# Outer taps of a grouped convolution taken apart, and weight quarters formed in other steps

**Trace summary.** How to read it: one execution, slowest core, us unless ns; L and a number is a source line. 1 busy time by engine, 2 the same in 40 slices (tenths; PEclk the granted TensorE clock), 3 DMA queues, 4 the chain that set the end, 5 groups by cost and what they waited for, 6 DMA issues and landing times.

```text
span 1743.9 us, 21989 instructions
## 1 busy us (share of the span) xinstructions
PE 1721.3 (99%) x8666; PEld 1460.0 (84%) x8666; DVE 986.6 (57%) x1260; ACT 671.4 (38%) x846; POOL 36.2 (2%) x70
## 2 busy tenths in 40 slices
PE   8999979999999999999999999999999999999998
PEld 6788868888888899999999888888888888888887
DVE  7756756664444578777675544455455554464443
ACT  6766556663222466555561221132233211121110
POOL 0001110000000000000000000000000000000000
PEclk9999989999999999999999999999999999999999
DMA  7869767665675667766665666568677898887764
GB/s 229 254 193 330 273 214 248 216 224 172 230 239 196 209 232 264 272 253 239 249 240 207 211 242 223 191 199 268 215 227 226 274 334 307 302 321 258 242 240 159
DMA packets 180143, 419.48 MB, mean 241 GB/s; under 512 B 50692, under 2 KB 90212, under 8 KB 175400
## 3 DMA queue, kind: packets, MB, share of 16 engines
q1 hardware_dynamic: 169960, 381.22, 64.4%
q0 software_dynamic: 9216, 33.56, 5.2%
q10 hardware_dynamic: 864, 3.29, 0.5%
HBM read 271.97 MB, written 146.03 MB: 240 GB/s over the span
## 4 chain that ended last, share of the span: by engine, by line
PE 92%; DMA 4%; DVE 3%; issue 1%; SPq 0%; POOL 0%; ACT 0%; DVEq 0%; ACTq 0%
PE acc L1439 67%; PE cps L1315 16%; PE acc L1346 3%; PE cps L1362 3%; DMA g<-in_L_ffn_kernel 2%; DMA T<-g 1%; PE acc L1394 1%; PE cps L1379 1%; DMA g<-in_L_ffn_lora_A 1%; DVE x_q L955 0%; PE cps L1372 0%; DMA b_raw<-shared_B 0%; DMA mixed_B<-b_raw 0%; DVE g L1024 0%; POOL g L677 0%
## 5 line engine op out<-in xcount | busy, mean ns | idle before, releaser
L1439 PE MATMUL acc<-w_hi,y_t 128*128 128x512 f32 x3584 | 995.1, 391 | 0.0
L1439 PEld LDWEIGHTS acc<-w_hi,y_t 128*128 128x128 f32 x3584 | 666.3, 188 | 136.1 <-issue 2.7
L1439 PE MATMUL acc<-w_lo,y_t 128*128 128x512 f32 x1792 | 553.7, 390 | 0.0
L1439 PEld LDWEIGHTS acc<-w_lo,y_t 128*128 128x128 f32 x1792 | 337.0, 188 | 71.5
L696 ACT COPY x_q<-x_raw 32x512 f32<-32x512 f32 x248 | 268.9, 1084 | 17.3 <-DVE x_lo L961 13.1
L1072 DVE TENSOR_TENSOR g<-acc,g 128x1024 f32<-128x1024 f32 x96 | 117.2, 1222 | 201.7 <-PE acc L1346 114.6
L1315 PE MATMUL cps<-cw_hi,x_hi 128*128 128x384 f32 (+2 forms) x768 | 228.9, 298 | 0.7 <-DVE x_lo L1131 0.7
L1315 PE MATMUL cps<-cw_lo,x_hi 128*128 128x384 f32 (+2 forms) x768 | 228.9, 298 | 0.0
L1315 PE MATMUL cps<-cw_hi,x_lo 128*128 128x384 f32 (+2 forms) x768 | 228.4, 297 | 0.0
L735 ACT CAST y_t<-g 128x1024 fp32r<-128x1024 f32 x95 | 100.3, 1055 | 328.0 <-PE acc L1439 299.1
L1032 DVE TENSOR_TENSOR y_t<-g,y_t 128x1024 fp32r<-128x1024 f32 x95 | 116.0, 1221 | 103.6 <-ACT y_t L735 103.4
(11 more groups left out here) (121 smaller groups left out, 945.3 us busy)
## 6 DMA issues: line engine op xcount, KB each, us to landing
g<-A SPq DMA_DIRECT2D x80, 512.0 KB, 4.9
g<-U SPq DMA_DIRECT2D x80, 512.0 KB, 6.4
A<-g SPq DMA_DIRECT2D x64, 512.0 KB, 4.7
g<-in_x SPq DMA_DIRECT2D x64, 512.0 KB, 6.4
out<-g SPq DMA_DIRECT2D x64, 512.0 KB, 3.5
x_raw<-in_x SPq DMA_DIRECT2D x31, 1024.0 KB, 5.3
U<-g SPq DMA_DIRECT2D x48, 512.0 KB, 3.7
g<-in_L_ffn_kernel POOLq DMA_DIRECT2D x32, 512.0 KB, 8.6
```

Source lines behind the costliest of these rows:

```text
L1439: ins = T.matmul(acc[:, b, m, :], y_buf[b][:, c, part, :], wt[:, k % SLOTS, m * 512:(m + 1) * 512], start=(c == 0 and part == 0 and wt is ...
```

**Starting point.**

- time, median of 3 runs: 1747.46 us (1746.62 to 1748.48)
- the profiled execution: 1745.75 us
- its span: 1743.9 us
- TensorE matmuls (PE), busy: 1721.3 us (99%), 8666 of them
- VectorE (DVE), busy: 986.6 us (57%)
- ScalarE (ACT), busy: 671.4 us (38%)
- DMA: 419.48 MB, 241 GB/s on average
- chain of waits, by engine: PE 92%, DMA 4%, DVE 3%
- chain of waits, by line: product L1439 67%, convolution L1315 16%

**Task.**

```
conv: x (32, 128, 2048), weight (128, 32, 9), 4 groups, stride 1, padding 4
  y = conv(x) + (cond @ c_weight.T)[:, :, None] + bias[None, :, None]
ffn on y seen as (8 samples, 1024 rows, 2048 wide), W (2048, 2048):
  A_eff = sum_n gate[b, n] lora_A[n]        B_eff = sum_n gate[b, n] lora_B[n]
  f = y @ W + ffn_bias + (y @ A_eff.T) @ B_eff.T + (y @ A_shared.T) @ B_shared.T
out = x + f
```

**Patch.** In 28 of the 32 convolutions (`v` not 0, 1, 16, 17) and three of their four groups, the two outer blocks of 128 columns (blocks 5 and 0) are no longer multiplied with `x_hi` inside the group's bank. One matmul of 256 columns an outer block, with the high and the low part of the weights side by side (`cw_both`), writes to a half of an `acc` bank; VectorE adds the two parts afterwards to the ends of `y_conv`, in two more instructions a group. The third group is evacuated last. TensorE waits for the free `acc` bank ahead of the first such pair, and for the first group's evacuation ahead of the third. The steps in which the chunks of W's quarters are formed change (`FORM_AT`), and in a step they come ahead of `copy_mixed_B`. In the preamble the buffers `mixed`, one transposition's place, and one wait ahead of a store change.

```diff
--- before.py
+++ after.py
@@ -43,13 +43,15 @@
 AX_PHASES = (0, 1, 3, 4)
 EARLY_SPLIT = {5: 0, 8: 1, 11: 2}
 STAGE_AT = {2: (0,), 3: (1,), 4: (2, 3), 6: (4,), 9: (5,), 12: (6,)}
-FORM_AT = {2: ((0, 0), (0, 1)), 3: ((1, 0), (1, 1)), 4: ((2, 0), (2, 1)), 5: ((3, 0),), 6: ((3, 1), (4, 0))} | {
-    u: ((u // 2 + 1, u % 2),) for u in range(9, 14)} | {7: ((4, 1),), 8: ((5, 0),)}
+FORM_AT = {u: ((j, 0), (j, 1)) for u, j in ((2, 0), (3, 1), (4, 2), (12, 6), (13, 7))} | {
+    u: (((u + 1) // 2, (u + 1) % 2),) for u in range(5, 11)}
 
 TAPS_OF = [(2, 1, 1, 0, 12, 0), (5, 0, 2, 0, 4, 12), (3, 2, 1, 0, 12, 4), (1, 0, 1, 4, 12, 0), (4, 3, 1, 0, 8, 8),
            (0, 3, 0, 8, 12, 0)]
 GROUPS = (2, 0, 3, 1)
+
+OUTER = (5, 0)
 
 def build(nc, x, cond, conv_bias, conv_w, c_weight, gate, W, ffn_bias, lora_A, lora_B, lora_As, lora_Bs, out):
@@ -87,8 +89,7 @@
         x_q = sb("x_q", [P, GR, S4, XW])
         x_hi = sb("x_hi", [P, GR, S4, XW], F32R)
         x_lo = sb("x_lo", [P, GR, S4, XW], F32R)
-        cw_hi = sb("cw_hi", [P, GR, 3, P], F32R)
-        cw_lo = sb("cw_lo", [P, GR, 3, P], F32R)
+        cw = sb("cw", [P, 2, GR, 3, P], F32R)
         b_raw = sb("b_raw", [P, HALF])
         b_hi = sb("b_hi", [P, HALF], F32R)
         b_two = sb("b_two", [P, HALF], F32R)
@@ -130,7 +131,9 @@
         ax_ps = cps[:, 2, 0:2 * P]
         ax_words = ax_hl[:].bitcast(F32)
         axd_words = axd_hl[:].bitcast(F32)
-        cw_strip = [w[:].rearrange("p g d m -> p g (d m)") for w in (cw_hi, cw_lo)]
+        cw_hi, cw_lo = cw[:, 0], cw[:, 1]
+        cw_strip = [w.rearrange("p g d m -> p g (d m)") for w in (cw_hi, cw_lo)]
+        cw_both = cw[:].rearrange("p a g d m -> p a g (d m)")
 
         wraw = b_raw[:, 0:GC * TAPS].rearrange("p (i k) -> p k i", k=TAPS)
@@ -151,8 +154,7 @@
         la_raw = [buf.rearrange("p a n -> p (a n)") for buf in (g[:, 2:4, :], g[:, 4:6, :], st[:, 0:2, :], st[:, 2:4, :])]
         gate_pair = [buf[:].rearrange("p (b k r) -> p b k r", b=NB, k=2) for buf in (ax_prev, ax_diff)]
-        mixed = [buf[:, i * 512:(i + 1) * 512] for buf in (b_raw, g[:, 2], g[:, 3]) for i in range(2)]
-        mixed = mixed[0:2] + mixed
+        mixed = [buf[:, i * 512:(i + 1) * 512] for buf in (b_raw, b_raw, g[:, 2], g[:, 3]) for i in range(2)]
         a_stage = [g[:, 6 + b].rearrange("p (q n) -> p q n", q=2 * NB) for b in range(2)]
 
@@ -239,6 +241,7 @@
         cb_in = [sem("cb_in0"), sem("cb_in1")]
         conv_done = sem("conv_done")
         y_evac = sem("y_evac")
+        y_added = sem("y_added")
         yc_out = [sem("yc_out0"), sem("yc_out1")]
         a1_in = [sem("a1_in0"), sem("a1_in1")]
         s1_ready = sem("s1_ready")
@@ -302,6 +305,19 @@
         def conv_index(u):
             return u % NP + (NP if u // NP == 2 else 0)
+        def outer_apart(v, i=0):
+
+
+            return v not in (0, 1, NP, NP + 1) and i < GR - 1
+
+        def conv_order(v):
+
+            return (0, 1, 3, 2) if outer_apart(v) else range(GR)
+
+        def added_index(v):
+
+            return v - 2 if v < NP else v - 4
+
         def conv_sample(v):
             return 2 * (v % NP) + v // NP
@@ -528,6 +544,7 @@
             load_t(0, 7)
             load_lora_A(0)
             load_lora_A(1)
+            sp.wait_ge(la_in[1], 16)
             store_y(0)
             load_lora_A(2)
             load_x(2)
@@ -866,9 +883,9 @@
             copy_mixed_A(5)
             x_split_half(1)
             copy_mixed_A(6)
+            perm_lora_B(0)
             y_hi(1)
             copy_mixed_A(7)
-            perm_lora_B(0)
             copy_turn(0)
             for u in range(1, NU):
@@ -967,10 +984,17 @@
             def y_group(v, i):
                 gr = GROUPS[i]
-                dve.wait_ge(conv_done, 4 * v + i + 1)
+                dve.wait_ge(conv_done, 4 * v + conv_order(v).index(i) + 1)
                 V.tensor_tensor(y_conv[:, :, gr * GC:(gr + 1) * GC], cps[:, gr, :].rearrange("p (t o) -> p t o", o=GC),
                                 ctx_bias[:, v % 2, gr * GC:(gr + 1) * GC].unsqueeze(1).to_broadcast([P, WIN, GC]),
-                                ALU.add).then_inc(y_evac, 1)
+                                ALU.add).then_inc(y_added if outer_apart(v, i) else y_evac, 1)
+                if outer_apart(v, i):
+
+                    ends = y_conv.rearrange("p (a t) o -> p a t o", t=4)[:, 0:4:3, :, gr * GC:(gr + 1) * GC]
+                    apart = acc[:, v % 2, i % 2, :].rearrange("p (a h t o) -> p a h t o", a=2, h=2, o=GC)
+                    for part in range(2):
+                        dve.wait_ge(y_added, (2 * GR - 2) * added_index(v) + 2 * i + part + 1)
+                        V.tensor_tensor(ends, apart[:, :, part], ends, ALU.add).then_inc((y_added, y_evac)[part], 1)
             def y_evacuate(v):
@@ -985,7 +1009,7 @@
                         dve.wait_ge(y_lo_ready, v)
                     else:
                         dve.wait_ge(s1_ready, v - NP)
-                for i in range(GR):
+                for i in conv_order(v):
                     y_group(v, i)
             def sums(u):
@@ -1267,10 +1291,10 @@
                     sum_ax(0)
                 if f in AX_PHASES:
                     sum_ax(u)
+                for j, half in FORM_AT.get(u, ()):
+                    form(j, half)
                 if u < NP:
                     copy_mixed_B(u)
-                for j, half in FORM_AT.get(u, ()):
-                    form(j, half)
                 if u in (NP - 1, 5 * NP):
                     bias_lo(0 if u == NP - 1 else 1)
                 if f + 1 < 7 and p in EARLY_SPLIT:
@@ -1284,6 +1308,22 @@
         @block.tensor
         def _(pe):
             T = nc.tensor
+
+            def apart(v, i):
+
+                gr = GROUPS[i]
+                if i >= 2:
+                    pe.wait_ge(y_evac, 4 * v + i - 1)
+                elif v < NP:
+                    pe.wait_ge(evac_act, v - 1)
+                else:
+                    pe.wait_ge(evac_dve, v - 1)
+                for blk, row, col, k0, k1, t0 in TAPS_OF:
+                    if blk in OUTER:
+                        n = 0 if t0 == 0 else 256
+                        ins = T.matmul(acc[:, v % 2, i % 2, n:n + 256], x_hi[:, gr, row, col:col + P],
+                                       cw_both[:, :, gr, k0 * GC:k1 * GC], start=True, stop=True)
+                ins.then_inc(conv_done, 1)
             def conv(v):
@@ -1309,12 +1349,18 @@
                             pe.wait_ge(bmix_copied, v - 1)
                     elif v in (NP, NP + 1) and i == 0:
                         pe.wait_ge(ax_ready, NP + v - 1)
-                    n = 0
-                    for _, row, col, k0, k1, t0 in TAPS_OF:
+                    if outer_apart(v) and i >= 2:
+                        apart(v, i - 2)
+                    n, last = 0, 13 if outer_apart(v, i) else 17
+                    for blk, row, col, k0, k1, t0 in TAPS_OF:
                         for xs, ws in ((x_hi, 0), (x_hi, 1), (x_lo, 0)):
+                            if outer_apart(v, i) and blk in OUTER and xs is x_hi:
+                                continue
                             ins = T.matmul(cps[:, gr, t0 * GC:(t0 + k1 - k0) * GC], xs[:, gr, row, col:col + P],
-                                           cw_strip[ws][:, gr, k0 * GC:k1 * GC], start=(n == 0), stop=(n == 17))
+                                           cw_strip[ws][:, gr, k0 * GC:k1 * GC], start=(n == 0), stop=(n == last))
                             n += 1
+                    if outer_apart(v, i):
+                        continue
                     ins.then_inc(conv_done, 1)
                     if v == 0 and i == 0:
@@ -1331,6 +1377,8 @@
                             ins = T.matmul(acc[:, 0, 0, 256 + j * CH:256 + (j + 1) * CH], one_row[j], ctx_sum,
                                            start=True, stop=True)
                         ins.then_inc(ctx_spread, 1)
+                if outer_apart(v):
+                    apart(v, 2)
             def lora(u):
                 n, b = lora_index(u), u % 2
@@ -1485,11 +1533,13 @@
             turn_A(3)
             conv(1)
             mix_A(4)
-            for n in range(5, 8):
+            for n in range(5, 7):
                 mix_A(n)
                 turn_A(n - 1)
+            mix_A(7)
+            turn_lora_B(0)
+            turn_A(6)
             turn_A(7)
-            turn_lora_B(0)
             mix_B(0)
             for u in range(1, NU):
```

**After the run.** The kernel now needs 1.5% less time.

| | before | after |
|---|---|---|
| median | 1747.97 us (4 runs, 1746.62 to 1750.01) | 1722.17 us (4 runs, 1718.04 to 1724.40) |
| ratio after / before | | 0.9849, 95% interval 0.9826 to 0.9871 |
| the profiled execution | 1745.75 us | 1724.40 us, the longest of the four |
| its span | 1743.9 us | 1722.6 us |
| TensorE matmuls | 8666, 1721.3 us busy | 8498, 1705.0 us busy |

The kernel is 25.8 us faster (1.5%), 3 us above the forecast of 1719. The span of the profiled execution fell by 21.3 us. The TensorE matmuls are 168 fewer, two in each of 84 groups.

A forecast was written before the change was run, and what follows sets the result against it. TensorE, busy 99% of the span with 92% of the chain of waits, was taken as the bound; 1747.5 - 18 (shorter intervals) - 12 (stall) + 2 (VectorE's adds) = 1719 us, range 1711 to 1733.

The forecast's parts named there:

- both sources: Shorter matmul intervals in 28 convolutions, 18 us, and one stall of the quarter chunks removed, 12 us, added up.
- A 128-column matmul costs nearly as much as a 256-column one: Convolution groups: four 128-column matmuls (0.43 us) replaced by two of 256 (0.24 us); 0.21 us used, 84 times, 18 us saved.
- The forecast's other figure: Convolution group of 2.45 us: 0.113 us per 128-column matmul, which would make the saving 0.22 us a group.
- The stall of the quarter chunks: Near 233.9 us VectorE waits 13.96 us for chunks and TensorE idles 9.64 us; the new schedule saves all 12 us.
- VectorE's added work is mostly absorbed: Two adds a group, 2.5 us a convolution, mostly fit VectorE's idle time; 2 us charged for the early steps.
- strongest way to the other side: VectorE limits all 28 changed convolutions, 2.5 us each landing on TensorE: 71 us against 30 gained, 1788 us; slower 0.04.

**Why the prediction was right, and where it was off.**

The kernel takes 1722.2 us where 1719 was forecast in a range of 1711 to 1733. The main cause of the gain of 25.8 us is the new schedule: alone, with the convolution as before, it gives 14.0 us (1734.0 us). It is also what lets the changed convolution gain at all, since the convolution's change alone costs 20 us. On top of the schedule the convolution gives another 11.8 us: 18.2 us of shorter matmul intervals less some 6 us that are lost again in phase 0. The forecast named both sources, but not that the second needs the first.

**A 128-column matmul costs nearly as much as a 256-column one: right.** The forecast read 0.11 us from start to start for the one and 0.12 us for the other, and counted 0.21 us for each of 84 groups, 18 us. In the profile a step of phase 2 went from 20.65 to 20.00 us, 0.22 us a group, 18.2 us over 28 convolutions. With each 256-column matmul done as two of 128 columns, and all else as in the changed kernel, the time went back up by 15.8 us, to 1737.9 us, and the step to 20.59 us, with VectorE's adds unchanged. So it is the number of short matmuls that counts, not the bank in which they accumulate. The forecast's other figure, 0.113 us from the whole group of 2.45 us, doesn't come out of its own terms: less two blocks of 0.54 us and two of 0.36 us, 0.65 us are left for six matmuls, 0.108 each. The 0.21 us that it used is near the measured 0.22 all the same. The Trainium skill ("TensorE: Matmul & The Clock Gate", LDWEIGHTS) gives a load of the stationary operand as its columns / 1.2 in ns, by which an estimate for the 128 columns that every matmul of the convolution loads is 107 ns. The traces agree with that in size: 0.11 us for a matmul of 128 columns, on average over three. No run here changes the load, so that it is the load that sets this time is argued and not shown. The same page (Back-to-back issue gap) gives 262 cycles for an isolated matmul of 256 columns, which is an estimate of 109 ns at 2.4 GHz; the rows show 0.12 us.

**The stall of the quarter chunks: right.** Second half of chunk 3 and first half of chunk 4 lay in one step with a store and a load by DMA between them; VectorE waited 13.96 us, and TensorE 9.64 us and then ran at 1.2 GHz (granted clock 0.50 from 241.87 to 246.98 us). The forecast counted 12 us for it. The changed schedule alone, with the convolution as before, takes 1733.95 us, 14 us less than the kernel before, and its steps are even at 23.34 us: 12.3 us come from the long step and 1.6 from an earlier one, which took 24.97 us and which the forecast didn't count. The changed kernel with only the old steps put back takes 1735.5 us, 13.4 us more.

**VectorE's added work is mostly absorbed, 2 us charged: right only with the new schedule, and too small.** The forecast took the idle time of VectorE in phase 2 as room enough, and there it is: no step of phase 2 with the changed convolution got longer. Phase 0 is another matter. By the medians the convolution's change is worth 11.8 us on top of the new schedule where its intervals give 18.2, so 6.4 us are lost, not 2 (an estimate from medians, each of which can be off by a microsecond or two). So the charge was about 4 us too small, and the schedule's gain of 14.0 us 2 us larger than forecast; the two make up most of the 3 us between 1719 and the measured 1722.2. The profiled execution, the slowest of the four, shows where: some 8 us in the first mix_B and two early steps (3.4, 2.3 and 2.3 us). Not all of it is shown to be VectorE's. Where the 3.4 us ahead of the first mix_B come from stays open: the six kernels with the outer blocks apart reach it between 74.1 and 76.5 us, the two without at 73.2 and 73.5, each in one profile, though the first such convolution comes only behind it. TensorE's waits for the load of lora_A are 1.9 us longer in the changed kernel's profile (4.3 us against 2.4).

**What was missed: the two parts are not independent.** The forecast added them up, and gave the order of forming and copy no value. Whether the changed convolution gains hangs on the forming being ahead of the mixed lora_B's copy and on its new steps; without both it is a loss:

| kernel | us | against before |
|---|---|---|
| convolution changed alone | 1768.2 | +20 |
| schedule changed alone | 1734.0 | -14 |
| both, but the copy ahead of the forming | 1748.6 | 0 |
| both, but the old steps for the chunks | 1735.5 | -12 |
| both, but the old preamble | 1727.2 | -21 |
| both (the change) | 1722.2 | -26 |

The copy waits for mix_B at the end of TensorE's product. What VectorE does behind it lies in the next step, ahead of the convolution's evacuation. With the forming there (2.4 us or 4.9 us, and more when chunks are late) VectorE comes to the first group about when TensorE has finished the fourth. The old convolution hardly cared, since it waited for no group inside itself: in the kernel before, with the forming behind the copy, every step from 251.40 us to the last but one took 23.34 us. The new one does care: the outer matmuls of the third group use the bank of the first, so they wait until VectorE has added the first group's parts. With the copy first, TensorE waited ten times for that, 19.6 us in all, and the kernel took 26.4 us more; with the old steps and the old preamble as well, eleven times, 34.7 us. With the forming first, it fills the 5.4 us in which VectorE would wait for mix_B, and one wait of 2.2 us is left. What the new order alone, without the new steps, is worth to the old convolution no run shows. The forecast's strongest way to the other side, VectorE as the limiter with 2.5 us a convolution and 1788 us, has TensorE waiting for VectorE in it too, but for the amount of its work. It is the order that counts: the kernel with the convolution changed alone has the same adds, was 30.8 us late at the end of phase 0, and gained 8.1 us behind it.

The three small changes in the preamble (a wait ahead of a store, and the places of lora_B's first permutation and first transposition) weren't priced either, and seem worth about 5 us (1727.2 against 1722.2 us; the ranges of four runs each miss each other by only 0.2 us). Without them the first outer matmul waited 3.9 us for ScalarE to free the accumulator bank, with them 0.56 to 2.1 us. Which of the three does it wasn't taken apart.

**What to carry to other kernels.**

Count short matmuls by the time from one start to the next, not by columns; where two of 128 columns share their stationary operand, one of 256 with both moving operands side by side does the work of both in nearly the time of one, at the price of adds elsewhere. When a change gives TensorE a new wait in the middle of a run of matmuls, ask in which order the engine waited for does its work, not how busy it is: put what doesn't depend on TensorE's last result ahead of what does, in the idle time, and not behind it, as long as its own input is there in time: with the old steps a late chunk held up the copy behind it, and TensorE waited 6.2 us. And time a change of several parts also part by part: here a part that is worth 12 us with its companion costs 20 without it.

**What the runs showed of the hardware that was not expected.**

A wait of TensorE can cost about twice its length, or hardly more than its length. In the kernel with the copy first, the view by stretches (us, busy us and matmuls of TensorE, granted clock, DMA share, GB/s) has these steps:

```profile
123.40:152.10 28.70, 25.64 (x129) 0.88 0.81 275
234.20:257.80 23.60, 22.91 (x129) 1.00 0.76 267
281.70:306.40 24.70, 22.88 (x129) 1.00 0.82 277
```

Two waits of 3.06 us of that kernel's TensorE, and what came behind the first, from its timeline:

```profile
136.59 0.80 PE L1324 MATMUL acc<-cw,x_hi 128*128 128x256 f32 x2 [3.06 <-DVE g L997]
137.19 1.05 PE L1487 MATMUL acc<-w_hi,y_t 128*128 128x512 f32 x2
138.04 1.05 PE L1487 MATMUL acc<-w_lo,y_t 128*128 128x512 f32 x2
...
389.69 0.51 PE L1324 MATMUL acc<-cw,x_hi 128*128 128x256 f32 x2 [3.06 <-DVE g L997]
```

The first step has the wait of 3.06 us at 136.59 and takes 28.7 us, 6.0 us more than the 22.69 of an undisturbed step; behind the wait two 512-column matmuls take 0.85 us from start to start instead of 0.46, from 137.2 to about 142 us (1.2 GHz, and then 2.4 again). The other two have waits of 0.69 and 1.82 us, a granted clock of 1.00, and cost 0.9 and 2.0 us. The other wait of 3.06 us, at 389.69, lies in a step of 25.98 us with a granted clock of 1.00 and cost only 3.3 us. So the length of the wait alone doesn't say what it costs; what does, no run shows. The Trainium skill ("TensorE: Matmul & The Clock Gate", What's actually happening) says that the clock is throttled by default and released by activity. The drop behind the first wait and the return behind resumed matmuls agree with it.

In the kernel with the convolution changed alone this is a part of the 20 us lost. Its TensorE was idle for 52.5 us of the span of 1766.6, against 22.6 of 1743.9 in the kernel before: 29.9 us more. Its matmuls were busy for 1714.1 us against 1721.3, only 7.2 us less where the shorter intervals alone give 18.2. The rest, 11 us, is an estimate of what the lower clock cost (mean over the span 0.987 against 0.995). Together: 29.9 - 7.2 = 22.7 us, the difference of the spans.
